# Ranking routed rows with five wide products instead of fourteen, in a kernel whose engine orders are written anew

## The chip, the cores and the metric

The kernel runs on 1 core of one Trainium2 chip. The metric is the device time of one execution in microseconds (us), lower is better. Five engines run side by side, each through its own list of instructions in order: PE (TensorE, matrix products and transposes), DVE (VectorE), ACT (ScalarE), POOL (GpSimd, which also issues the scattering DMAs) and SP (SyncE, which only issues DMAs). They wait for each other through semaphores.

## The reference, cut to what matters

Input x is 16 sequences of 512 tokens with 128 features, in fp32. Two blocks follow each other, each inside a residual with layer norms:

```
x = x + layernorm(attn(layernorm(x)))
x = x + layernorm(ffn(layernorm(x)))

attn: xz = layernorm(x) @ in_proj.T -> x_in, z (256 each)
      u = silu(conv over 4 tokens of x_in, 256 -> 256 channels)
      delta, B, C = u @ x_proj.T (1, 16, 16);  d = softplus(delta * dt_w + dt_b)
      h[t] = h[t-1] * exp(-d[t]) + B[t] u[t];  y[t] = h[t] . C[t]
      out = (y * silu(z)) @ out_proj.T + residual
ffn:  probs = softmax(x @ Wr + br) over 16 experts, the 2 largest chosen and weighed
      for each expert: y = (silu(x @ W1) * (x @ W3)) @ W2, layer norm, gamma, beta
      out = weighed sum of the two chosen experts' y
```

## The kernel before

The program has three stages. **Stage 1** does the whole first block and the routing, one sequence of 512 tokens after the other, as a pipeline: the work on one sequence is cut into some hundred small steps, and in each round ("unit") every engine does steps of several sequences. Each engine's `unit(q)` is a hand-written list of steps, and `q[j]` is the sequence that entered j rounds ago; `run_units` plays it round after round, and the engines find each other by semaphores alone (`need(eng, sem, s, per, k)`). The first and last units lack some steps. **Stage 2** is a loop over 143 tiles of 128 routed rows, each through one expert. **Stage 3** adds the two expert results per token, normalises and stores.

The steps of stage 1 that the change and the prediction touch, in the order in which one sequence meets them:

- PE's `conv(s, f, k)` are four products per half f, then ACT's `conv_out` makes u, ACT's `decay` and `decay_from_tanh` (line 746) make dec1 = exp(-d).
- POOL's `carry(s, 1)` (line 544) multiplies u by dec1 into R, and `join(s, 1)`, `join(s, 2)`, `join(s, 4)`, `join(s, 8)` (lines 564, 567) multiply neighbouring decays. `carry(s, 2)`, `carry(s, 4)`, `carry(s, 8)` go on in R, each after ACT's `r_half(s, h)` has copied the half it overwrites. PE turns these copies (`r_turn`), and `level(s, h)` multiplies them with masked Gram matrices (`gram`, `mask`); ACT's `yh_copy` takes the results.
- DVE's `fold(s, h)` (line 1095) and `gather(s, h)` (line 1107) add the levels into y, h = 8, 4, 2, 1; PE's `bc_turn(s, 1)` of the next sequence waits for `fold(s, 8)`. `decayed` (line 1113), `with_diagonal` (1119) and `gated` (1126) finish y. PE's `project_out` (1608) needs `gated` and the ranks of the sequence before.
- `attend` (line 1134), `stats_3`, `aggr_3`, `var_3` (1152) on DVE, `rstd_3` on POOL (a power, line 518), then `residual` on DVE (1170), `stats_4`, `aggr_4`, `var_4` (1188), `rstd_4` on POOL (524), `shift_4` on DVE (1194), `xf_norm` and `xf_twice` on ACT: the normalised row that is routed.
- `xf_turn`, `route` on PE, `logits`, `largest`, `where`, `choose` on DVE: one-hot matrices of the chosen experts, `chosen_b` in bf16, for the 4 tiles of 128 tokens of the sequence.
- `rank` on PE (line 1635) counts, for each token and expert, how many tokens before it chose that expert: for tile t the strictly lower triangle times tile t plus ones times every tile before it, and a fifth row block for the total. That is 14 products of 16 columns. `positions` on DVE (1245) turns this into row addresses, `address` on POOL casts them, `token` writes token numbers into the rows (it waits until the DMAs of two sequences ago have landed, since the buffer is one of two), and `send(s, t)` (594) issues two scattering DMAs for tile t.

`keep_warm(n)` on PE (line 1419) issues n products whose result nobody reads; they fill stretches in which PE would stand.

Of the kernel before, what the change touches and what calls it, by code (L numbers as in the profile page):

```python
# [5 lines left out]
P = 128  # L6
# [5 lines left out]
NT4 = SEQ // P  # L12
# [78 lines left out]
def sandwich(nc, NS, x, norm_w, norm_b, in_w, in_wT, conv_wT, conv_b, x_wT, dt_w, dt_b, out_wT, masks, blockmask, next_d, ident_d,  # L91
# [13 lines left out]
    with ctx:  # L105
# [87 lines left out]
        lower_f = sb("lower_f", [P, P])  # L193
        half = sb("half", [P, 1])

        stats1 = sb("stats1", [P, NT4, 6])
# [303 lines left out]
        def _(eng):  # L500
# [95 lines left out]

            def unit(q):
                send(q[7], 0)
                send(q[7], 1)
# [6 lines left out]
                token(q[5])  # L606
                carry(q[3], 1)
                join(q[3], 1)
                join(q[3], 2)
                address(q[6])  # L610
                join(q[3], 4)
                rstd_3(q[5])
                carry(q[3], 2)
                rstd_4(q[5])
            run_units(NS, NS + DEPTH, unit)
            eng.wait_ge(rstd4, NS)
# [58 lines left out]
        def _(eng):  # L675
            eng.dma_start(raw_w[:, :], conv_wT).then_inc(conv_w_loaded, 16)
            eng.dma_start(inner_w[:, :, :], in_w.rearrange("(m p) d -> p m d", p=P)).then_inc(conv_w_loaded, 16)
            for dst, src in ((xproj[:, :, :], x_wT.rearrange("(m p) f -> p m f", p=P)), (block_mask[:, :], blockmask),
                             (dtw[:, 0:1], dt_w[0:P, :]), (dtw[:, 1:2], dt_w[P:DI, :]),
                             (dtb[:, 0:1], dt_b[0:P].rearrange("(p o) -> p o", o=1)), (dtb[:, 1:2], dt_b[P:DI].rearrange("(p o) -> p o", o=1))):  # L680
                eng.dma_start(dst, src).then_inc(w_loaded, 16)
            eng.wait_ge(first_loaded, 16 * 5)

# [186 lines left out]

            def unit(q):
                conv_out(q[4], 1)
                r_half(q[5], 4)
                xft_copy(q[7])
                xn_full(q[3])
                rt_copy(q[5], 2)
                r_half(q[5], 8)
                xs_copy(q[4])
                rt_copy(q[5], 4)
                rt_copy(q[5], 8)  # L880
                decay(q[4])
                gram_copy(q[5])
                yh_copy(q[5], 2)
# [20 lines left out]
                xf_twice(q[6])  # L904
            run_units(NS, NS + DEPTH, unit)
# [63 lines left out]
        def _(eng):  # L969
            def keep_taps():  # L970
# [257 lines left out]
            def choose(s):  # L1228
# [26 lines left out]
            def unit(q):  # L1255
# [3 lines left out]
                expand(q[4], 1)  # L1259
                var_1(q[1])  # L1260
                shift_3(q[6])
                fold(q[5], 8)
                shift_4(q[6])
                gather(q[5], 8)
                fold(q[5], 4)
# [7 lines left out]
                odd(q[4])  # L1273
                decayed(q[5])
                logits(q[6])
                with_diagonal(q[5])
                largest(q[6])
# [5 lines left out]
                positions(q[6])  # L1283
                shift_1(q[1])
                stats_1(q[0])
                dots(q[3])
                aggr_1(q[0])
# [4 lines left out]
                var_3(q[5])  # L1292
                scan(q[4], 1)
                residual(q[5])
                expand(q[3], 0)
            run_units(NS, NS + DEPTH, unit)
# [118 lines left out]
        def _(eng):  # L1415
# [212 lines left out]
            def rank(s):  # L1628
                if s is None:
                    return  # L1630
                need(eng, chosen_ready, s, 1, 1)
                for t in range(NT4 + 1):
                    r = pB[:, 0, RANK + t * NE:RANK + (t + 1) * NE]
                    for n in range(min(t + 1, NT4)):
                        i = eng.matmul(r, (lower_b if n == t else ones_b)[:, :], chosen_b[:, n, :], start=n == 0, stop=n == min(t, NT4 - 1))
                i.then_inc(rank_mm, 1)

            def unit(q):
                diag_turn(q[5])
                gram(q[5], 4)  # L1640
                xf_turn(q[7])
                gram(q[5], 2)
                r_turn(q[5], 2)
                x_turn(q[3])
                route(q[7])
                project_state(q[4])
                r_turn(q[5], 4)
                r_turn(q[5], 8)
                delta_turn(q[4])
                conv(q[3], 0, 0)  # L1650
                level(q[5], 2)
                gram(q[5], 8)
                r16_turn(q[5], 0)
                conv(q[3], 0, 1)
# [20 lines left out]
                conv(q[3], 1, 2)  # L1675
                odd_turn(q[4])
                conv(q[3], 1, 3)
            run_units(NS, 17, unit)
            diag_turn(12)
            gram(12, 4)  # L1680
            xf_turn(10)
            gram(12, 2)
            r_turn(12, 2)
            x_turn(14)
            route(10)
            project_state(13)
            r_turn(12, 4)
            r_turn(12, 8)
            delta_turn(13)
            conv(14, 0, 0)  # L1690
            level(12, 2)
            gram(12, 8)
            r16_turn(12, 0)
            conv(14, 0, 1)
# [21 lines left out]
            odd_turn(13)  # L1716
            conv(14, 1, 3)
            diag_turn(13)
            gram(13, 4)
            xf_turn(11)  # L1720
            gram(13, 2)
            r_turn(13, 2)
            x_turn(15)
            route(11)
            project_state(14)
            r_turn(13, 4)
            r_turn(13, 8)
            delta_turn(14)
            conv(15, 0, 0)
            level(13, 2)  # L1730
            gram(13, 8)
            r16_turn(13, 0)
            conv(15, 0, 1)
# [21 lines left out]
            odd_turn(14)  # L1755
            conv(15, 1, 3)
            diag_turn(14)
            gram(14, 4)
            xf_turn(12)
            gram(14, 2)  # L1760
            r_turn(14, 2)
            route(12)
            project_state(15)
            r_turn(14, 4)
            r_turn(14, 8)
            delta_turn(15)
            level(14, 2)
            gram(14, 8)
            r16_turn(14, 0)
            eng.wait_ge(dec1_ready, 2 * NS - 1)  # L1770
            keep_warm(1)
            rank(12)
# [13 lines left out]
            bc_turn(15, 0)  # L1786
            keep_warm(5)
            bc_turn(15, 1)
            odd_turn(15)
            diag_turn(15)  # L1790
            keep_warm(4)
            gram(15, 4)
            xf_turn(13)
            gram(15, 2)
            r_turn(15, 2)
            route(13)
            keep_warm(2)
            r_turn(15, 4)
            r_turn(15, 8)
            level(15, 2)  # L1800
            keep_warm(5)
            gram(15, 8)
            r16_turn(15, 0)
            keep_warm(1)
            rank(13)
# [11 lines left out]
            from_state(15, 1)  # L1817
            keep_warm(14)
            xf_turn(14)
            keep_warm(2)  # L1820
            route(14)
            keep_warm(15)
            rank(14)
            keep_warm(4)
            project_out(15)
            keep_warm(36)
            xf_turn(15)
# [3 lines left out]
            rank(15)  # L1831
            keep_warm(14)
            eng.wait_ge(lg_read, NS)
# [6 lines left out]
            i.then_inc(cols_mm, 1)  # L1840
            keep_warm(40)

# [92 lines left out]
```

## Time and profile before

| what | before |
|---|---|
| median of 3 runs | 993.47 us (992.59 to 995.46) |
| the profiled execution, its own time | 995.43 us |
| its span, first to last instruction | 993.60 us |
| busy: PE, DVE, ACT, POOL | 948.8, 730.8, 694.4, 630.6 us |
| stage 1, until the first expert product | 536.9 us |
| stage 2, the tile loop | some 408 us |
| mean granted TensorE clock | 0.977 |

The profiled execution took 1.83 us beside its span. Times in the rows below count from the span's start. A granted clock of 1.00 is 2.4 GHz, 0.50 is 1.2 GHz. PE's busy share of 95% holds fillers too, and a matmul's end is modelled, so the share alone does not say that PE is the bound.

### The profile page before, as it was taken

What the parts mean: (1) busy time and instruction counts of PE and PEld (TensorE: products, weight loads), DVE (VectorE), ACT (ScalarE), POOL (GpSimd) and SP (SyncE); (2) the same over time, 40 slices, a digit from 0 to 9 for tenths busy, and PEclk for the clock granted to TensorE, in tenths of its full rate; (3) what the DMA queues carried; (4) which work ended last, traced back from release to release, by engine and by line L of the source; (5) the groups of instructions that cost most, each with busy time, mean ns of one, the idle gap of its engine ahead of it and who ended that gap; (6) DMA issues with size and microseconds to landing.
All of it is one profiled execution on the core that took longest, in us unless ns stands there. A gap on an engine that the chain in (4) does not pass through costs nothing.

```text
span 993.6 us, 26836 instructions
## 1 busy us (share of the span) xinstructions
PE 948.8 (95%) x7297; PEld 837.5 (84%) x7297; DVE 730.8 (74%) x2523; ACT 694.4 (70%) x1358; POOL 630.6 (63%) x813
## 2 busy tenths in 40 slices
PE   7999999999999999998879999999999999999984
PEld 4777887787777777888768999999999999999941
DVE  2378988899999998888731777777777777777646
ACT  3777778777778777675213788777778777787426
POOL 2345777778777777776442666666666666576637
PEclk9999999999999999999888999999999999999988
DMA  4001223211111111101663511111111111111094
GB/s 133 12 12 33 92 91 97 67 55 42 54 52 52 49 38 40 36 31 44 253 259 103 187 47 50 49 50 50 46 47 48 48 49 48 43 54 49 12 332 175
DMA packets 54160, 75.26 MB, mean 76 GB/s; under 512 B 11103, under 2 KB 32865, under 8 KB 53376
## 3 DMA queue, kind: packets, MB, share of 16 engines
q1 hardware_dynamic: 42784, 54.87, 17.5%
q0 software_dynamic: 8672, 16.93, 4.8%
q10 hardware_dynamic: 2560, 1.75, 0.6%
q8 instruction: 64, 1.05, 0.4%
q14 instruction: 80, 0.66, 0.2%
HBM read 47.09 MB, written 27.41 MB: 75 GB/s over the span
## 4 chain that ended last, share of the span: by engine, by line
PE 67%; POOL 10%; DVE 9%; issue 7%; DMA 3%; ACT 2%; SPq 1%; another core or an unknown queue 1%; POOLq 0%; DVEq 0%; ACTq 0%
PE pA L1859 11%; PE pR L1859 11%; PE pA L1448 8%; PE pB L1867 5%; PE pY L1867 5%; PE pY L1562 4%; PE pB L1474 3%; POOL chosen_scratch L636 2%; PE pY L1530 2%; PE pR L1546 2%; DVE x L1170 2%; PE pB L1608 2%; PE pR L1572 1%; POOL ers L626 1%; PE pB L1851 1%
## 5 line engine op out<-in xcount | busy, mean ns | idle before, releaser
L636 POOL DMA_INDIRECT chosen_scratch<-yo,got_id x143 | 146.9, 1027 | 93.7 <-issue 87.9
L938 ACT ACTIVATE stage<-w_sb 128x1024 f32 x143 | 151.2, 1057 | 59.4 <-issue 59.4
L594 POOL DMA_INDIRECT slots_scratch<-xrow,send_at x128 | 149.9, 1171 | 36.0 <-issue 32.9
L1334 DVE TENSOR_TENSOR hidT<-pR,sil 128x512 f32<-128x512 f32 x143 | 98.9, 692 | 85.3 <-ACT sil L933 60.2
L1859 PE MATMUL pA<-xsT,stage 128*128 128x128 f32 x1144 | 152.0, 276 | 0.4 <-ACT xsT L922 0.4
L1859 PE MATMUL pR<-xsT,stage 128*128 128x128 f32 x1144 | 152.0, 276 | 0.0
L1859 PEld LDWEIGHTS pA<-xsT,stage 128*128 128x128 f32 x1144 | 140.0, 193 | 0.6 <-ACT xsT L922 0.6
L1859 PEld LDWEIGHTS pR<-xsT,stage 128*128 128x128 f32 x1144 | 139.9, 193 | 0.0
L1448 PE MATMUL pA<-xn,taps 128*128 128x512 f32 x256 | 129.8, 593 | 1.0 <-ACT xn L699 1.0
L626 POOL TENSOR_TENSOR ers<-eve,neg_half 128x1 f32<-128x1 f32 x143 | 81.7, 571 | 54.2 <-DVE eve L1346 32.6
L933 ACT ACTIVATE sil<-pA 128x512 f32<-128x512 f32 x143 | 85.4, 597 | 27.6 <-PE pA L1859 23.2
L544 POOL TENSOR_TENSOR R<-R,dec 128x512 f32<-128x512 f32 x48 | 62.8, 1309 | 31.6 <-ACT Rh L797 31.0
L1867 PE MATMUL pB<-w_sb,hidT 128*128 x576 | 76.2, 275 | 0.0
L1867 PE MATMUL pY<-w_sb,hidT 128*128 x568 | 75.0, 275 | 0.0
L1867 PEld LDWEIGHTS pB<-w_sb,hidT 128*128 128x128 f32 x576 | 70.1, 192 | 0.2 <-issue 0.2
L928 ACT ACTIVATE wb<-gb,got 128x128 f32 x143 | 57.5, 402 | 17.6 <-issue 5.7
L1867 PEld LDWEIGHTS pY<-w_sb,hidT 128*128 128x128 f32 x568 | 69.1, 192 | 0.0
L1419 PE MATMUL pA<-ident 128*128 128x128 f32 x422 | 56.9, 295 | 0.7 <-issue 0.7
L1419 PEld LDWEIGHTS pA<-ident 128*128 128x128 f32 x422 | 54.6, 210 | 1.3 <-issue 1.3
L1562 PEld LDWEIGHTS pY<-G,RT 128*128 128x128 f32 x384 | 49.4, 197 | 7.1 <-issue 6.9
L1562 PE MATMUL pY<-G,RT 128*128 128x128 f32 x384 | 52.5, 281 | 0.0
L1448 PEld LDWEIGHTS pA<-xn,taps 128*128 128x128 f32 x256 | 40.8, 191 | 13.7 <-issue 13.7
(195 smaller groups left out, 2127.8 us busy)
## 6 DMA issues: line engine op xcount, KB each, us to landing
got<-slots_scratch SPq DMA_DIRECT2D x143, 65.0 KB, 1.9
w_sb<-chosen_scratch SPq DMA_DIRECT2D x16, 512.0 KB, 5.4
w_sb<-in_w_dram SPq DMA_DIRECT2D x1, 6144.0 KB
xin<-in_x_dram SPq DMA_DIRECT2D x16, 256.0 KB
xr<-in_x_dram SPq DMA_DIRECT2D x16, 256.0 KB, 3.0
x_scratch<-x SPq DMA_DIRECT2D x16, 256.0 KB
w_sb<-in_w_dram SPq DMA_DIRECT2D x4, 1024.0 KB
fx<-x_scratch SPq DMA_DIRECT2D x1, 4096.0 KB
```

Source lines behind the costliest of these rows:

```text
L544: eng.tensor_tensor(halves(R[:, :, :], h)[:, :, 0:h], src, pairs(decs(s, h))[:, :, 1:2].broadcast_to([P, SEQ // h, h]), ALU.mult).then_inc ...
L594: eng.indirect_dma_start(slots_d, bass.IndirectOffsetOnAxis(ap=send_at[:, s % 2, k, t:t + 1], axis=0), xrow[:, s % 2, k, t, :], None).then ...
L626: eng.tensor_tensor(ers[:, q % 2:q % 2 + 1], eve[:, q % 2:q % 2 + 1], neg_half[:, 0:1], ALU.pow).then_inc(epow, 1)
L636: eng.indirect_dma_start(chosen_d, bass.IndirectOffsetOnAxis(ap=got_id[:, j % NGOT:j % NGOT + 1], axis=0), yo[:, q, :], None, bounds_check ...
L933: eng.activation(sil[:, p, :], pA[:, p, :], ACT.Silu).then_inc(sil_ready, 1)
L938: eng.activation(stage[:, j % NSTAGE, :, :].rearrange("p k f -> p (k f)"), w13_sb[:, bass.ds(e, 1), :, :].rearrange("p o k f -> p (o k f)" ...
L1334: eng.tensor_tensor(hidT[:, p, :], pR[:, p, :], sil[:, p, :], ALU.mult).then_inc(hid_ready, 1)
L1419: eng.matmul(pA[:, 1, 0:P], w, w, start=True, stop=True)
L1448: i = eng.matmul(pA[:, f, :], taps[:, k, tile(f)], xn[:, s % 2, w], start=k == 0, stop=k == TAPS - 1)
L1562: i = eng.matmul(pY[:, BANK[h], (2 * m + g) * P:(2 * m + g + 1) * P], RT[:, AT[h], g, m, :], G[:, AT[h], g, :], start=True, stop=True)
L1859: i = eng.matmul(out[:, j % 2, tile(c)], stage[:, j % NSTAGE, k, tile(c)], xsT[:, j % 2, :], start=True, stop=True)
L1867: i = eng.matmul((pB, pY)[p][:, 1, 0:D], hidT[:, p, tile(c)], w2_sb[:, c, bass.ds(e, 1), :].rearrange("p o d -> p (o d)"), start=c == 0, s ...
```

## The change

1. `rank` is five products of 80, 64, 48, 32 and 16 columns that add up in one PSUM row. For it `chosen_b` gets a fifth tile of zeros in front (one more DVE memset at the start).
2. Every engine's `unit` list is in another order, and the lists that were written out for PE's last units follow it. PE: `odd_turn` and the last `conv` product open the unit instead of closing it (the same place in the stream), `r_turn(2)` comes before the Gram products, `project_state` before `route`, `diag_turn` after `route`, `r_turn(4)` after the first product of `conv`. ACT: `xf_twice` goes to the next unit's start, `yh_copy(2)` ahead of `decay`, `rt_copy(4)` behind it, `r_odd` and `weights` earlier.
3. POOL: `send(0)` stands between `rstd_3` and `carry(2)`, `rstd_4` before `send(1)`; `address` is ahead of `carry(1)` and `token` behind `join(1)`.
4. POOL's last steps are written out by hand: half of the sends of sequence 14 stand before `rstd_3(15)`, and `token(15)` behind `rstd_4(15)`.
5. Fillers: most counts near the end of stage 1 changed, the largest from 36 to 46 before `xf_turn(15)` and from 40 to 50 before the tile loop.
6. ACT does one Silu of a constant before it waits for its first input.

```diff
+            eng.activation(sil_first[:, :], neg_half[:, 0:1], ACT.Silu)
             eng.wait_ge(first_loaded, 16 * 5)
...
-        chosen_b = sb("chosen_b", [P, NT4, NE], bf16)
+        chosen_b = sb("chosen_b", [P, NT4 + 1, NE], bf16)
...
-                for t in range(NT4 + 1):
-                    r = pB[:, 0, RANK + t * NE:RANK + (t + 1) * NE]
-                    for n in range(min(t + 1, NT4)):
-                        i = eng.matmul(r, (lower_b if n == t else ones_b)[:, :], chosen_b[:, n, :], start=n == 0, stop=n == min(t, NT4 - 1))
+                eng.matmul(pB[:, 0, RANK:TOTAL + NE], ones_b[:, :], chosen_b[:, :, :], start=True, stop=False)
+                eng.matmul(pB[:, 0, RANK:TOTAL], lower_b[:, :], chosen_b[:, 1:NT4 + 1, :], start=False, stop=False)
+                for k in range(2, NT4 + 1):
+                    i = eng.matmul(pB[:, 0, RANK + k * NE:TOTAL + NE], ones_b[:, :], chosen_b[:, 1:NT4 + 2 - k, :], start=False, stop=k == NT4)
                 i.then_inc(rank_mm, 1)
...
-            keep_warm(36)
+            keep_warm(46)
             xf_turn(15)
...
-            keep_warm(40)
+            keep_warm(50)
```

POOL in the middle of stage 1, one round of the kernel before, from `rstd_3` (rs3) on; R with dec2, dec4 and dec8 are the carries, slots_scratch the sends:

```order
L518 TENSOR_TENSOR rs3<-ve3,neg_half 128x4
L544 TENSOR_TENSOR R<-R,dec2 128x256x2
L524 TENSOR_TENSOR rs4<-ve4,neg_half 128x4
L594 DMA slots_scratch<-xrow,send_at 133248x130 x4
L544 TENSOR_TENSOR R<-R,dec4 128x128x4
L594 DMA slots_scratch<-xrow,send_at 133248x130 x2
L544 TENSOR_TENSOR R<-R,dec8 128x64x8
```

The same stretch of the changed kernel:

```order
L519 TENSOR_TENSOR rs3<-ve3,neg_half 128x4
L595 DMA slots_scratch<-xrow,send_at 133248x130 x2
L545 TENSOR_TENSOR R<-R,dec2 128x256x2
L525 TENSOR_TENSOR rs4<-ve4,neg_half 128x4
L595 DMA slots_scratch<-xrow,send_at 133248x130 x2
L545 TENSOR_TENSOR R<-R,dec4 128x128x4
L595 DMA slots_scratch<-xrow,send_at 133248x130 x2
L545 TENSOR_TENSOR R<-R,dec8 128x64x8
```

Two DMA issues moved in between `rstd_3` and `carry(2)`, and only two stand ahead of `carry(4)`.

DVE in the middle of stage 1, before, from the end of `scan` on: `residual` (x), `expand` (BC), `stats_4`, `aggr_4`, `var_4`, `expand`, `shift_3`, `fold(8)`, `shift_4`, `gather(8)`:

```order
L1170 SCALAR_TENSOR_TENSOR x<-at,rs,xr 128x128 x4
L1026 TENSOR_TENSOR BC<-xs,block_mask 128x512
L982 BN_STATS stats<-x 128x6 x4
L988 BN_AGGR mv<-stats 128x2 x4
L1188 TENSOR_SCALAR ve<-mv 128x4
L1026 TENSOR_TENSOR BC<-xs,block_mask 128x512
L1158 SCALAR_TENSOR_TENSOR shift<-mv,rs 128x4
L1095 TENSOR_TENSOR y_both<-pY,dec 128x64x8
L1194 SCALAR_TENSOR_TENSOR shift<-mv,rs 128x4
L1107 TENSOR_TENSOR y_both<-y_both,Yh 128x64x8
```

The same stretch of the changed kernel:

```order
L1050 TENSOR_TENSOR BC<-xs,block_mask 128x512
L1194 SCALAR_TENSOR_TENSOR x<-at,rs,xr 128x128 x4
L1006 BN_STATS stats<-x 128x6 x4
L1012 BN_AGGR mv<-stats 128x2 x4
L1212 TENSOR_SCALAR ve<-mv 128x4
L1050 TENSOR_TENSOR BC<-xs,block_mask 128x512
L1182 SCALAR_TENSOR_TENSOR shift<-mv,rs 128x4
L1119 TENSOR_TENSOR y_both<-pY,dec 128x64x8
L1131 TENSOR_TENSOR y_both<-y_both,Yh 128x64x8
L1218 SCALAR_TENSOR_TENSOR shift<-mv,rs 128x4
```

The first `expand` now stands ahead of `residual`, and `shift_4` behind `gather(8)`.

POOL at the end of stage 1, before, from `token(15)` (xrow<-tokid) and `address(14)` on:

```order
L575 COPY xrow<-tokid 128x8
L582 CAST send_at<-pos 128x8
L518 TENSOR_TENSOR rs<-ve,neg_half 128x4
L524 TENSOR_TENSOR rs<-ve,neg_half 128x4
L594 DMA slots_scratch<-xrow,send_at 133248x130 x8
```

The same end in the changed kernel, from `address(14)` on:

```order
L583 CAST send_at<-pos 128x8
L595 DMA slots_scratch<-xrow,send_at 133248x130 x4
L519 TENSOR_TENSOR rs<-ve,neg_half 128x4
L595 DMA slots_scratch<-xrow,send_at 133248x130 x2
L525 TENSOR_TENSOR rs<-ve,neg_half 128x4
L595 DMA slots_scratch<-xrow,send_at 133248x130 x2
L576 COPY xrow<-tokid 128x8
```

`token(15)` moved from ahead of `rstd_3(15)` to behind all sends of sequence 14.

## Rows read from the trace of the kernel before

**Rows 1.** Busy time by stretch: length, PE, PEld, DVE, ACT, POOL, PEclk, DMA.

```profile
92.35:174.61 82.26, 82.26 (x602) 67.16 (x602) 74.09 (x253) 65.19 (x137) 61.40 (x60) 1.00 0.27 85
174.61:202.56 27.95, 27.65 (x202) 22.17 (x202) 25.14 (x84) 21.98 (x47) 20.58 (x21) 1.00 0.26 84
202.56:402.26 199.70, 195.88 (x1402) 156.07 (x1402) 183.80 (x579) 153.32 (x316) 150.21 (x148) 1.00 0.14 45
402.26:429.92 27.66, 27.49 (x199) 22.16 (x198) 24.20 (x74) 20.13 (x43) 21.32 (x21) 1.00 0.15 43
429.92:536.90 106.98, 89.97 (x694) 84.88 (x694) 63.40 (x231) 34.64 (x74) 56.56 (x59) 0.87 0.40 145
```

**Rows 2.** Timeline of an early unit (start, us, engine, instruction, [idle before <-releaser]).

```profile
119.40 1.22 DVE L1113 TENSOR_TENSOR y_both<-y_both,dec 128x1024 f32<-128x1024 f32 x1
...
127.03 0.23 DVE L1245 TENSOR_TENSOR place<-pB,running 128x64 f32<-128x64 f32 x1 [1.20 <-PE pB L1635]
...
135.49 1.14 DVE L1170 SCALAR_TENSOR_TENSOR x<-at,rs,xr 128x128 f32<-128x128 f32 x4
...
136.30 2.09 POOL L544 TENSOR_TENSOR R<-R,dec 128x512 f32<-128x512 f32 x1 [1.06 <-ACT Rh L797]
```

**Rows 3.** Timeline of a late unit: POOL, DVE, PE.

```profile
316.68 1.16 POOL L544 TENSOR_TENSOR R<-R,dec 128x512 f32<-128x512 f32 x1
...
333.66 1.29 POOL L544 TENSOR_TENSOR R<-R,dec 128x512 f32<-128x512 f32 x1 [0.26 <-ACT Rh L797]
337.82 1.39 POOL L524 TENSOR_TENSOR rs<-ve,neg_half 128x4 f32<-128x4 f32 x1 [2.87 <-DVE ve L1188]
339.39 1.57 POOL L594 DMA_INDIRECT slots_scratch<-xrow,send_at  x1 [0.18 <-issue]
341.26 1.04 POOL L594 DMA_INDIRECT slots_scratch<-xrow,send_at  x1 [0.30 <-issue]
...
316.99 1.93 DVE L1113 TENSOR_TENSOR y_both<-y_both,dec 128x1024 f32<-128x1024 f32 x1
...
333.44 2.19 DVE L1170 SCALAR_TENSOR_TENSOR x<-at,rs,xr 128x128 f32<-128x128 f32 x4 [0.28 <-POOL rs L518]
335.55 0.68 DVE L1026 TENSOR_TENSOR BC<-xs,block_mask 128x512 f32<-128x512 f32 x1
...
339.30 0.63 PE L1495 MATMUL pY<-ident,BC 128*128 128x128 f32 x4 [0.55 <-DVE y_both L1095]
```

**Rows 4.** The chain that ended last, in that unit: start, us, what.

```profile
320.12 0.86 PE pA L1448 x2
...
323.77 0.34 PE pB L1635 x14
...
327.36 1.15 ACT dec L746
```

**Rows 5.** Timeline of the start, ACT.

```profile
9.71 1.28 ACT L690 ACT_TABLE_LOAD   x1 [9.71 <-DVE shift L1014]
```

**Rows 6.** Timeline of the end of stage 1: DVE, POOL, PE.

```profile
466.26 0.22 DVE L1245 TENSOR_TENSOR place<-pB,running 128x64 f32<-128x64 f32 x1 [1.10 <-PE pB L1635]
...
497.24 0.17 DVE L1152 TENSOR_SCALAR ve<-mv 128x4 f32<-128x4 f32 x1
...
516.74 0.23 DVE L1245 TENSOR_TENSOR place<-pB,running 128x64 f32<-128x64 f32 x1 [5.29 <-remote]
...
498.57 0.20 POOL L575 COPY xrow<-tokid 128x8 f32<-128x8 f32 x1 [8.90 <-DMA slots_scratch<-xrow,send_at]
...
498.86 1.04 POOL L518 TENSOR_TENSOR rs<-ve,neg_half 128x4 f32<-128x4 f32 x1
...
494.32 9.34 PE L1419 MATMUL pA<-ident 128*128 128x128 f32 x72
505.73 0.66 PE L1617 MATMUL pB<-ident,xrow 128*128 128x128 f32 x4 [2.07 <-ACT xrow L842]
...
536.23 0.30 PE L1851 MATMUL pB<-ident,got 128*128 128x128 f32 x1 [1.39 <-DMA got<-slots_scratch]
```

More of the change, by code:

```diff
@@ L597, in unit @@
             def unit(q):
+                rstd_3(q[6])
                 send(q[7], 0)
+                carry(q[4], 2)
+                rstd_4(q[6])
                 send(q[7], 1)
@@ L605, in unit @@
                 join(q[4], 8)
-                token(q[5])
+                address(q[6])
                 carry(q[3], 1)
                 join(q[3], 1)
+                token(q[5])
                 join(q[3], 2)
-                address(q[6])
                 join(q[3], 4)
[L612 to L615, printed above, removed]
+            run_units(NS, 20, unit)
+            rstd_3(14)
+            send(13, 0)
+            rstd_4(14)
+            send(13, 1)
+            send(13, 2)
+            send(13, 3)
+            address(14)
+            send(14, 0)
+            send(14, 1)
+            rstd_3(15)
+            send(14, 2)
+            rstd_4(15)
+            send(14, 3)
+            token(15)
+            address(15)
+            send(15, 0)
+            send(15, 1)
+            send(15, 2)
+            send(15, 3)
             eng.wait_ge(rstd4, NS)
@@ L978, in keep_taps @@
                 eng.memset(ones_b[:, :], 1.0).then_inc(lower_ready, 1)
+                eng.memset(chosen_b[:, 0:1, :], 0.0).then_inc(lower_ready, 1)
             def bn_stats(src, stats, moments):
@@ L1293, in unit @@
                 scan(q[4], 1)
+                expand(q[3], 0)
                 residual(q[5])
-                expand(q[3], 0)
             run_units(NS, NS + DEPTH, unit)
@@ L1717, in _ @@
             conv(14, 1, 3)
-            diag_turn(13)
[L1719 to L1726, printed above, removed]
+            r_turn(13, 2)
+            gram(13, 4)
+            gram(13, 2)
+            xf_turn(11)
+            x_turn(15)
+            project_state(14)
+            route(11)
+            diag_turn(13)
             r_turn(13, 8)
+            level(13, 2)
             delta_turn(14)
             conv(15, 0, 0)
-            level(13, 2)
+            r_turn(13, 4)
+            r16_turn(13, 0)
             gram(13, 8)
-            r16_turn(13, 0)
             conv(15, 0, 1)
@@ L1756, in _ @@
             conv(15, 1, 3)
-            diag_turn(14)
[L1758 to L1763, printed above, removed]
+            r_turn(14, 2)
+            gram(14, 4)
+            gram(14, 2)
+            xf_turn(12)
+            project_state(15)
+            route(12)
+            diag_turn(14)
+            r_turn(14, 8)
+            level(14, 2)
+            delta_turn(15)
             r_turn(14, 4)
-            r_turn(14, 8)
-            delta_turn(15)
-            level(14, 2)
+            r16_turn(14, 0)
             gram(14, 8)
-            r16_turn(14, 0)
             eng.wait_ge(dec1_ready, 2 * NS - 1)
-            keep_warm(1)
+            keep_warm(3)
             rank(12)
@@ L1786, in _ @@
             bc_turn(15, 0)
-            keep_warm(5)
+            keep_warm(6)
             bc_turn(15, 1)
             odd_turn(15)
-            diag_turn(15)
[L1791 to L1798, printed above, removed]
+            r_turn(15, 2)
+            keep_warm(6)
+            gram(15, 4)
+            gram(15, 2)
+            xf_turn(13)
+            keep_warm(2)
+            route(13)
+            diag_turn(15)
             r_turn(15, 8)
             level(15, 2)
-            keep_warm(5)
+            r_turn(15, 4)
+            keep_warm(2)
+            r16_turn(15, 0)
             gram(15, 8)
-            r16_turn(15, 0)
-            keep_warm(1)
+            keep_warm(3)
             rank(13)
@@ L1817, in _ @@
             from_state(15, 1)
-            keep_warm(14)
+            keep_warm(16)
             xf_turn(14)
```

78 lines of the change are left out of this document (41 added, 37 removed).

## The prediction, made before the changed kernel ran

> **What bounds the kernel now.** I read the page first (PE 95% busy), then the busy time by stretch, then the timelines of one early and one late unit of stage 1, the chain that ended last, and the timelines of the start and of the end of stage 1. The diff touches nothing in stages 2 and 3 but the fillers ahead of the tile loop, so stage 1 decides.
>
> The busy times by stretch show two paces in one and the same loop [rows 1]. The first three full units take 82.26 us, 27.42 each, and PE is busy in all of it: PE's own list is the bound. The seven units from 202.56 on take 199.70, 28.53 each, with the same 200 PE records per unit (602 / 3, 1402 / 7); PE has gaps there. DVE's busy time rises from 24.70 (74.09 / 3) to 26.26 (183.80 / 7) per unit, though it runs the same instructions. Over the twelve units from 92.35 to 429.92 the mean is 28.13 (337.57 / 12).
>
> The two timelines say which instructions grew. `decayed` takes 1.22 early [rows 2] and 1.93 late, where it starts at 316.99 while POOL's `carry(4)` runs from 316.68 to 317.84 [rows 3]. `residual` takes 1.14 early [rows 2] and 2.19 late, where it starts at 333.44 and `carry(2)` runs beside it from 333.66 [rows 3]. These are 0.71 and 1.05 us, more than the 1.56 by which DVE grew. Early, `carry(2)` starts at 136.30, when `residual` (135.49) is nearly done, and it is POOL that is long, 2.09 against 1.29 [rows 2, 3]. So a DVE instruction that reads two tiles and a POOL carry hold each other up.
>
> In the late unit the chain runs from ACT's `decay_from_tanh` at 327.36 [rows 4] through POOL's `carry(1)`, `join` and `rstd_3` to `residual`, which waits 0.28 for `rstd_3`, then through `expand` and `fold(8)` to PE's `bc_turn` at 339.30, which has stood 0.55 [rows 3, 4]. PE then leads back to the next `decay_from_tanh`. One turn of this loop is one unit, 28.53, and it is 1.1 longer than PE's list.
>
> **The change part by part.** The sum is made against the profiled execution, 995.43 (span 993.60), which is 1.96 above the median of 993.47; I take the difference over to the median.
>
> *Five products.* Fourteen take 0.34 us [rows 4], 24 ns each. Two passes of 512 columns of a convolution take 0.86 [rows 4], 0.84 ns per column and pass; at that, 14 x 16 columns would be 0.19, so columns are not what is paid now. Five products cost at least 5 x 24 ns = 0.12 and at most 240 columns x 0.84 ns = 0.20. I take 0.16 and save 0.18 per unit; the added zero tile and memset are one small DVE instruction at the start. The Trainium skill (TensorE: Matmul & The Clock Gate, "Wait — 56ns, not 53.3ns?") says that matmuls never start closer together than about 25 ns, however few columns they have, and that wide ones go at the array's clock; an estimate from it is 33 + 27 + 3 x 25 = 135 ns, which would save 0.03 us more per unit. The trace agrees with the floor (24 ns).
>
> PE's list so becomes 27.42 - 0.18 = 27.24 us. The rest of PE's order moves steps by at most some 2 us inside the unit and adds none.
>
> *POOL's and DVE's order in the loop.* `send(0)`, two issues of 1.57 and 1.04 with 0.18 and 0.30 around them, 3.09 in all [rows 3], now stands between `rstd_3` and `carry(2)`. `residual` starts when `rstd_3` ends and takes 1.14, so it is over before `carry(2)` can begin: 1.05 less on the loop. `expand` (0.60 until the next starts, 335.55 to 336.15) goes ahead of `residual`, into the wait for `rstd_3`: up to 0.60 less. `token` comes into the loop behind `join(1)`, some 0.2 more. The loop becomes 28.53 - 1.05 - 0.60 + 0.20 = 27.08, below PE's 27.24. `decayed` is on no part of it that waits, but DVE gains its 0.71 if `carry(4)`, now behind one pair of issues instead of two, falls elsewhere; it will meet `fold(1)` or `gather(1)` and cost up to the same there. I take nothing for that. PE's list is then the bound in all twelve units: 12 x (28.13 - 27.24) = **-10.7 us**. Bounds: 0.18 x 12 = -2.2 with the loop as it is, -10.9 with the cheapest ranks.
>
> *What the move could cost.* `rstd_4` now waits for POOL to finish the pair and `carry(2)`. In the late unit POOL stood 2.87 ahead of `rstd_4`, waiting for `var_4` [rows 3], and the pair is 3.09: 0.2 late at most. `shift_4` waits for it, but now behind `gather(8)` as well, 0.7 later than before. So nothing is added; the cover gone, each us that `rstd_4` is late stands on DVE, with all folds behind it.
>
> *Early Silu.* ACT loads a function table for 1.28 us at 9.71, when the first shift is ready and everything waits for the first norm [rows 5]. The listing of the changed kernel has one table load, ahead of the Silu, and none at the first norm; ACT is idle until 9.71. **-1.3 us**, bounds 0 and -1.28. The filling of the pipeline up to 92.35 I leave at zero, with 1.5 either way, since each step there runs once.
>
> *End of stage 1* (429.92 to 536.90, 106.98 us [rows 1]). First, `place(13)` stands 1.10 for `rank` [rows 6], which is late because `carry(4)` waits behind two pairs of sends; with one pair in an idle place it is not: -1.1, bounds 0 and -2. Second, `rstd_3(15)` starts at 498.86, because `token(15)` ahead of it waits 8.90 for sends to land, though `var_3` was done at 497.41 [rows 6]: -1.4 by the new place of `token(15)`. But the filler before `xf_turn(15)` grows by 10 (20 passes). It ran 72 passes in 9.34 (0.13 each) and PE then stood 2.07 [rows 6]; 20 more are 2.6, so 0.5 + 1.4 = 1.9 would be lost again. Net +0.5, bounds -1.4 and +1.9. Third, the filler ahead of the tile loop grows likewise by 20 passes, 2.6 at the same price against an idle 1.39 [rows 6]: +1.2, bounds 0 and +1.5. Fourth, `place(15)` waits 5.29 with a releaser that the view does not name [rows 6]; it waits for the ranks alone. No row says how much of it hangs on the count of products: bounds 0 and -3.4 (9/14 of 5.29); I take -1.5. End: -1.1 + 0.5 + 1.2 - 1.5 = **-0.9**, bounds -6.8 and +3.4.
>
> Sum: -10.7 - 1.3 - 0.9 = -12.9: 982.5 in a profiled execution, **980.6** as a median.
>
> **The rivals.**
>
> *The late pace stays* (chance 0.17): the loop finds another collision and twelve units stay at 28.13 less the ranks' 0.18 at best. For it: the early pace, too, was lost at 174.61 for no cause in the program [rows 1], and three carries still run beside two-input DVE work. The Trainium skill (SBUF — State Buffer, "Who interferes with whom") says that a DVE instruction with two SBUF inputs and a GpSimd instruction that reads SBUF exclude each other for the whole instruction, whichever starts first. The trace agrees in size (1.05 and 0.71 beside carries of 1.29 and 1.16 [rows 3]). By rows: one such hold of 1.05 on the loop makes it 28.13. Against it: the hold on `residual` cannot recur unless `send(0)` is not ready. Time: 993.47 - 2.2 - 1.3 - 0.9 = 989.1.
>
> *Gain lost in the fillers* (0.10): late pace stays and the end costs its upper bound, +3.4: 993.47 - 2.2 - 1.3 + 3.4 = 993.4, no change.
>
> *Slower: `shift_4` stops DVE* (0.13). If `carry(2)` and `rstd_4` behind the pair come a whole pair late, DVE stands 3.09 at `shift_4` in each unit. DVE's unit early is 24.70 busy and, of 2.72 idle, 1.20 is the wait for ranks [rows 2]; so 27.42 - 1.20 + 3.09 = 29.3, twelve units +14.2, and 993.47 + 14.2 - 2.2 = 1005.5. It decides when the stand exceeds 2.1 us (27.42 - 1.20 + 2.1 = 28.32, where 12 x 0.19 pays the start's and the end's gain). Against it: POOL stood 2.87 in that place [rows 3].
>
> **How the numbers follow.** The forecast, PE's list as the bound in most units, gets 0.60, its own range 975 to 986 (the end's bounds, and up to 0.4 us per unit of leftover waits). About 0.3%, 3 us, is what a measurement of this kernel can tell from no change. Faster: 0.60 + 0.17 = 0.77; within: 0.10; slower: 0.13. The range 972 to 991 takes in the late pace's 989.1 and, below, the sum with the cheapest ranks and the end's lower bound (980.6 - 0.2 - 5.9 = 974.5) and the start's 1.5; it leaves out the no-change and slower cases.
>
> **What would show it.** In the stretch of the twelve units each should be 27.2 to 27.3 with PE busy throughout; `residual` 1.14 and never beside `carry(2)`; five rank products near 0.16; no table load ahead of the first norm, which starts about 9.7; `rstd_3(15)` right after `var_3`; PE's wait before `xf_turn(15)` and the first tile gone. I am wrong if units stay above 28, if `shift_4` shows a wait of a us or more on `rstd_4`, or if the end of stage 1 grows.

## The result, and the profile after

The changed kernel takes 976.92 us, median of 8 runs (976.1 to 978.06), against 993.88 (991.94 to 996.78): a ratio of 0.983, 95% interval 0.982 to 0.984, 17.0 us less. The profiled execution took 976.99, its span is 975.20. Cut at the same instructions, the two spans differ like this (the profiled execution of before, 995.43, is 1.6 above its median, so the parts add up to 18.4 and not 17.0):

| stretch | before | after | forecast | measured |
|---|---|---|---|---|
| to `project_out(1)` | 100.72 | 98.33 | -1.3 | -2.39 |
| twelve units, to `project_out(13)` | 337.83 | 326.09 | -10.7 | -11.74 |
| end of stage 1, to the first `x_t` | 97.68 | 99.16 | -0.9 | +1.48 |
| tile loop, to the last `down` | 401.59 | 400.11 | 0 | -1.48 |
| stage 3 | 55.78 | 51.51 | 0 | -4.27 |

Busy time by stretch (columns as in [rows 1]): six units, the end of stage 1, and stage 3, of the changed kernel.

```profile
207.40:370.70 163.30, 163.30 (x1149) 132.80 (x1148) 150.47 (x504) 129.49 (x270) 124.15 (x126) 1.00 0.16 48
424.42:523.58 99.16, 84.52 (x644) 80.34 (x643) 56.73 (x206) 28.67 (x62) 49.41 (x53) 0.90 0.44 156
923.69:975.20 51.51, 36.97 (x157) 21.77 (x155) 29.55 (x163) 23.45 (x64) 32.59 (x43) 0.90 0.65 245
```

PE is busy in all of 163.30 us: 27.22 per unit, where [rows 1] had 28.53. DVE's busy time is 25.08 per unit, not 26.26. The late pace is gone.

Timeline of the ranks in such a unit, then of POOL and DVE around `rstd_3`, `residual` and the carries (columns as in [rows 2]).

```profile
314.59 0.20 PE L1657 MATMUL pB<-chosen_b,ones_b 128*128 128x80 bf16 x1
314.63 0.19 PE L1658 MATMUL pB<-chosen_b,lower_b 128*128 128x64 bf16 x1
314.66 0.22 PE L1660 MATMUL pB<-chosen_b,ones_b 128*128 128x48 bf16 x3
314.74 0.64 PE L1596 MATMUL pR<-ident,R 128*128 128x128 f32 x4
...
323.58 1.07 POOL L595 DMA_INDIRECT slots_scratch<-xrow,send_at  x1 [0.20 <-issue]
324.96 0.97 POOL L595 DMA_INDIRECT slots_scratch<-xrow,send_at  x1 [0.30 <-issue]
325.96 1.30 POOL L545 TENSOR_TENSOR R<-R,dec 128x512 f32<-128x512 f32 x1
327.38 1.42 POOL L525 TENSOR_TENSOR rs<-ve,neg_half 128x4 f32<-128x4 f32 x1
333.23 1.47 POOL L545 TENSOR_TENSOR R<-R,dec 128x512 f32<-128x512 f32 x1 [1.65 <-ACT Rh L820]
337.14 1.24 POOL L545 TENSOR_TENSOR R<-R,dec 128x512 f32<-128x512 f32 x1
...
324.23 1.13 DVE L1194 SCALAR_TENSOR_TENSOR x<-at,rs,xr 128x128 f32<-128x128 f32 x4
329.21 0.15 DVE L1218 SCALAR_TENSOR_TENSOR shift<-mv,rs 128x4 f32<-128x4 f32 x1
332.99 0.69 DVE L1131 TENSOR_TENSOR y_both<-y_both,y_odd 128x512 f32<-128x512 f32 x1
334.86 1.25 DVE L1137 TENSOR_TENSOR y_both<-y_both,dec 128x1024 f32<-128x1024 f32 x1
336.17 1.25 DVE L1143 TENSOR_TENSOR y_both<-y_both 128x1024 f32<-128x1024 f32 x1
```

The product behind the ranks starts 0.15 us after their first (314.59 to 314.74), for 0.34 [rows 4]. `residual` (L1194) takes 1.13 and is over at 325.36, before `carry(2)` begins at 325.96; in [rows 3] it took 2.19 beside it. `shift_4` (L1218) waits for nothing. New to look at are the last rows of each engine: `gather(1)` (L1131) begins 0.24 us ahead of `carry(4)` (333.23), and `with_diagonal` (L1143) 0.97 ahead of `carry(8)` (337.14). Both are at their usual length; how narrow that is, an experiment below shows.

The first norm: it starts at 9.51 with no table load ahead. Before, the load of [rows 5] stood there and the norm began at 11.01, 1.5 us later.

```profile
9.51 1.65 ACT L713 ACTIVATE xb<-xin,shift,rs 128x128 f32<-128x128 f32 x4 [2.99 <-DVE shift L1038]
```

The end of stage 1, which was longer in this profile: timelines of POOL and DVE around `rstd_3(15)` (L519), then of PE and SP around the first tile.

```profile
477.98 0.98 POOL L595 DMA_INDIRECT slots_scratch<-xrow,send_at  x1 [0.94 <-POOL send_at L583]
481.18 0.96 POOL L595 DMA_INDIRECT slots_scratch<-xrow,send_at  x1 [2.22 <-issue]
482.44 0.96 POOL L595 DMA_INDIRECT slots_scratch<-xrow,send_at  x1 [0.30 <-issue]
483.71 0.95 POOL L595 DMA_INDIRECT slots_scratch<-xrow,send_at  x1 [0.31 <-issue]
484.69 1.04 POOL L519 TENSOR_TENSOR rs<-ve,neg_half 128x4 f32<-128x4 f32 x1
...
481.03 0.17 DVE L1176 TENSOR_SCALAR ve<-mv 128x4 f32<-128x4 f32 x1
485.76 1.14 DVE L1194 SCALAR_TENSOR_TENSOR x<-at,rs,xr 128x128 f32<-128x128 f32 x4 [4.56 <-POOL rs L519]
...
504.67 2.77 PE L1443 MATMUL pA<-ident 128*128 128x128 f32 x22
508.51 0.40 PE L1443 MATMUL pA<-ident 128*128 128x128 f32 x2 [1.07 <-issue]
512.81 10.93 PE L1443 MATMUL pA<-ident 128*128 128x128 f32 x73 [0.34 <-issue]
523.58 0.27 PE L1878 MATMUL pB<-ident,got 128*128 128x128 f32 x1
...
517.20 8.14 SPq L472 DMA_DIRECT2D got<-slots_scratch  x8
```

`var_3(15)` is done at 481.20, but POOL is in the four issues of `send(14, 0)` and `send(14, 1)`, with a pause of 2.22 among them, until 484.66; `rstd_3(15)` is 3.5 us late. Later the load of the first `got` tile is issued at 517.20, and PE is in its filler until 523.58, 6.4 us on; before, the first `x_t` came 1.9 behind its load (issued at 534.34) and had waited 1.39 for it [rows 6].

How long this end takes differs between executions. The kernel without the early Silu (below) has the same end, with `rstd_3(15)` 3.5 us late as well; there it took this (busy time by stretch, to be held against the 99.16 above):

```profile
425.80:520.22 94.42, 79.07 (x643) 74.83 (x643) 56.74 (x206) 28.68 (x62) 49.54 (x53) 0.96 0.45 162
```

The granted clock was 0.96 for 0.90. Over the seven profiles whose kernels have this order of POOL's last steps and 100 passes of filler, the length is 94.4 to 99.2. So the +1.48 of the table is one execution's, and does not tell what the change does to the end.

Stage 3 is not changed. Its first pairs, timeline of PE, the kernel before and then the changed one:

```profile
951.75 3.78 PE L1890 MATMUL pA<-w_sb,ident 128*128 128x512 f32 x4 [3.20 <-DMA w_sb<-chosen_scratch]
```

```profile
935.96 1.98 PE L1917 MATMUL pA<-w_sb,ident 128*128 128x512 f32 x4 [1.55 <-DMA w_sb<-chosen_scratch]
```

Before, PE stood 3.20 for a load and then took 3.78 for four passes, and the granted clock was 0.65 (951.70 to 960.00); after, 1.55 and 1.98, and 1.00 (935.90 to 945.00). The same code took 51.2 in the profile of the old order with five products (below), so I do not count these 4.3 us to the change.

### The profile page after: what moved, and what is told of

It reads as the page before. It is cut to its first block, busy times and chain, and to the rows that moved or that the text cites. A ratio compares the mean times of both kernels' runs of the same rounds, so it can differ in the third digit from the quotient of the medians.

```text
span 975.2 us, 26657 instructions
## 1 busy us (share of the span) xinstructions
PE 941.0 (96%) x7207; PEld 834.9 (86%) x7207; DVE 722.8 (74%) x2524; ACT 689.2 (71%) x1358; POOL 619.5 (64%) x813
## 4 chain that ended last, share of the span: by engine, by line
PE 79%; DVE 7%; POOL 6%; issue 5%; DMA 1%; ACT 1%; POOLq 0%; DVEq 0%; SPq 0%; ACTq 0%
PE pA L1886 11%; PE pR L1886 11%; PE pA L1472 11%; PE pB L1894 5%; PE pY L1894 5%; PE pY L1586 4%; PE pA L1443 3%; PE pB L1498 3%; PE pB L1632 3%; PE pA L1487 3%; PE pY L1622 3%; POOL chosen_scratch L656 2%; PE pY L1605 2%; PE pY L1554 2%; PE pR L1570 2%
## 5 line engine op out<-in xcount | busy, mean ns | idle before, releaser
L961 ACT ACTIVATE stage<-w_sb 128x1024 f32 x143 | 151.2, 1057 | 55.8 <-issue 55.7
L595 POOL DMA_INDIRECT slots_scratch<-xrow,send_at x128 | 134.6, 1051 | 35.3 <-issue 31.3
L1443 PE MATMUL pA<-ident 128*128 128x128 f32 x476 | 64.3, 295 | 3.9 <-issue 3.9
L1443 PEld LDWEIGHTS pA<-ident 128*128 128x128 f32 x476 | 61.2, 209 | 5.0 <-issue 4.8
L1586 PE MATMUL pY<-G,RT 128*128 128x128 f32 x384 | 51.5, 278 | 0.0
L1383 DVE SCALAR_TENSOR_TENSOR yo<-yg,erw,wb 128x128 f32<-128x128 f32 x143 | 49.0, 343 | 1.3 <-POOL erw L649 1.2
```

The source lines that it names most:

```text
L595: eng.indirect_dma_start(slots_d, bass.IndirectOffsetOnAxis(ap=send_at[:, s % 2, k, t:t + 1], axis=0), xrow[:, s % 2, k, t, :], None).then ...
L961: eng.activation(stage[:, j % NSTAGE, :, :].rearrange("p k f -> p (k f)"), w13_sb[:, bass.ds(e, 1), :, :].rearrange("p o k f -> p (o k f)" ...
L1443: eng.matmul(pA[:, 1, 0:P], w, w, start=True, stop=True)
L1586: i = eng.matmul(pY[:, BANK[h], (2 * m + g) * P:(2 * m + g + 1) * P], RT[:, AT[h], g, m, :], G[:, AT[h], g, :], start=True, stop=True)
```

## The experiments

Ratios are to the kernel before on the same chip (993.66 to 995.29 in the three sets). The edits are cut to the lines that matter.

**Five products alone**, in the kernel before:

```
-    for t in range(NT4 + 1): ... (lower_b if n == t else ones_b) ...
+    ... the five products, chosen_b with its zero tile, as in the change
```

> The kernel before with nothing but the five wide products and their zero tile. Loop theory: the late pace of 28.5 us per unit is set by the loop ACT, POOL, residual, expand, fold(8), PE, in which the ranks have no part; so the late units stay at 28.4 to 28.6 us with residual at about 2.2 us beside carry(2), and the time is 991.5 to 994, at most 2.5 us below the kernel before (0.18 in a few units and the end's 1.5). Rival, ranks theory: the ranks, or PE's late signal behind fourteen small products, set the late pace; then most of the units' 11.7 us comes back here, the units take 27.2 to 27.5, and the time is 981 to 985.

Measured: 988.03 (984.2 to 992.65), ratio 0.993, 0.991 to 0.995: 7 us less, between the theories. The profiled execution is the shortest of the nine. In it the early units take 27.21; the late pace is there (`residual` and `decayed` long as in [rows 3]), but at 28.15, not 28.59 (seven units, 210.11 to 407.18, against 211.09 to 411.22). Of these 0.44 us the shorter list gives 0.21; the other 0.23 I could not assign. Timeline of DVE at `place(15)`, and of POOL's last send ahead of it:

```profile
507.61 0.95 POOL L594 DMA_INDIRECT slots_scratch<-xrow,send_at  x1 [0.30 <-issue]
...
509.91 0.23 DVE L1246 TENSOR_TENSOR place<-pB,running 128x64 f32<-128x64 f32 x1 [4.90 <-remote]
```

`place(15)` waits 4.90 with five products too, and begins 1.3 us after POOL's last send. So five products alone do not shorten its wait.

**Fourteen products** in the changed kernel:

```
-    ... the five products
+    ... the fourteen of before, reading chosen_b[:, n + 1, :]
```

> The changed kernel with the old fourteen rank products, everything else as changed. If PE's list is the bound and the ranks are only 0.18 us per unit of it: units of 27.35 us, 16 x 0.18 = 2.9 at most, 979 to 980.5. Rival, ranks theory: the fourteen products bring the late signal back, place waits over 1 us and the units go back above 28; 986 to 991.

Measured: 978.73, ratio 0.983, 0.981 to 0.985. Busy time of six units, and timelines of PE at the last four products and of DVE at `place`:

```profile
208.90:373.40 164.50, 164.50 (x1202) 134.00 (x1202) 149.92 (x505) 129.63 (x270) 124.22 (x126) 1.00 0.17 48
```

```profile
316.94 0.24 PE L1660 MATMUL pB<-chosen_b,ones_b 128*128 128x16 bf16 x4
...
317.84 0.23 DVE L1269 TENSOR_TENSOR place<-pB,running 128x64 f32<-128x64 f32 x1 [0.97 <-PE pB L1660]
```

27.42 per unit, and PE is busy in all of it. So in the new order the products are worth 0.20 us per unit, the ratio stays 0.983, and all that is left of the gain comes from the other edits; alone, in the old order, the same products had brought 7 us. `place` begins 0.66 after the recorded end of the last product, and nothing is longer for it.

**`send(0)` back** behind `rstd_4`, in the changed kernel:

```
     rstd_3(q[6])
-    send(q[7], 0)
     carry(q[4], 2)
     rstd_4(q[6])
+    send(q[7], 0)
```

> The changed kernel with send(0) of the loop put back behind rstd_4, so that carry(2) again follows rstd_3 at once; the end of GpSimd's order stays as changed. Loop theory: residual meets carry(2) again and takes 2.1 to 2.2 us where they meet; with expand still ahead of residual the loop is 27.08 + 1.05 = 28.1, so units take 27.5 to 28.1 and the time is 981 to 988. Rival, no loop: PE's list has slack enough elsewhere, the units stay at 27.2 and the time within 1.5 us of 976.9.

Measured: 984.68, ratio 0.990, 0.988 to 0.992. Groups of DVE by line over 200 us (busy, mean ns of one | idle before):

```profile
L1194 DVE SCALAR_TENSOR_TENSOR x<-at,rs,xr 128x128 f32<-128x128 f32 x28 | 15.6, 615 | 0.0
L1137 DVE TENSOR_TENSOR y_both<-y_both,dec 128x1024 f32<-128x1024 f32 x7 | 13.5, 1928 | 0.0
```

`residual` (four instructions of 615 ns, 2.2 us in all) and `decayed` (1.93) are back at their late lengths of [rows 3], and units take 28.05 instead of 27.21. One moved pair of issues does this.

**`send(0)` moved alone**, in the kernel before:

```
-    send(q[7], 0)
     send(q[7], 1)
     ...
     rstd_3(q[5])
+    send(q[6], 0)
     carry(q[3], 2)
```

> The kernel before with one step moved in GpSimd's loop: send(0) stands between rstd_3 and carry(2). Nothing else is changed. Loop theory: residual goes back to 1.14 us, the loop becomes 28.53 - 1.05 = 27.48, about PE's own 27.42; the units take 27.4 to 27.7, and the time is 984 to 989. Rival, ranks theory: the late pace stays, 992 to 995. Third: rstd_4 comes too late for the old order of DVE, where shift_4 stands ahead of gather(8); then shift_4 shows a wait on rstd_4 of 0.5 us or more in each unit and the gain shrinks below 5 us.

Measured: 995.41, ratio 1.000, 0.999 to 1.001. Units take 28.6. Groups of DVE by line:

```profile
L1119 DVE TENSOR_TENSOR y_both<-y_both 128x1024 f32<-128x1024 f32 x8 | 15.9, 1982 | 0.0
L1107 DVE TENSOR_TENSOR y_both<-y_both,y_odd 128x512 f32<-128x512 f32 x7 | 10.7, 1529 | 0.2
L1170 DVE SCALAR_TENSOR_TENSOR x<-at,rs,xr 128x128 f32<-128x128 f32 x28 | 8.0, 348 | 0.4
```

The late pace stayed, as the rival had it, but not for the rival's reason. `residual` is short again (348 ns each), as the loop theory says, and `shift_4` hardly waits (1.0 us in seven units). But `with_diagonal` (L1119, 1.98) and `gather(1)` (L1107, 1.53) became long: the later carries now meet them. The loss moved, and its sum stayed.

**VectorE's order as before**, in the changed kernel (unit of DVE only):

```
-    gather(q[5], 8)
     shift_4(q[6])
+    gather(q[5], 8)
     ...
-    expand(q[3], 0)
     residual(q[5])
+    expand(q[3], 0)
```

(and `var_1`, `logits` and `dots` in their old places)

> The changed kernel with VectorE's order within a unit as before (expand behind residual, shift_4 ahead of gather(8), logits ahead of with_diagonal), the other engines as changed. Lock theory: in the changed kernel gather(1) starts 0.24 us ahead of carry(4), so GpSimd waits and not VectorE; in the kernel with only send(0) moved it starts 0.31 behind, and then gather(1) takes 1.53 in place of 0.70 and with_diagonal 1.98 in place of 1.25. expand behind residual puts gather(1) 0.6 later, behind carry(4): both get long again, units take 27.9 to 28.6 us, and the time is 985 to 993. Rival, PE's list is the bound with room to spare: units of 27.2, 976 to 978.

Measured: 985.47, ratio 0.991, 0.989 to 0.993; units 27.93. Timelines of POOL's `carry(4)` and `carry(8)` and of DVE's `gather(1)` and `with_diagonal`:

```profile
338.83 1.27 POOL L545 TENSOR_TENSOR R<-R,dec 128x512 f32<-128x512 f32 x1 [1.08 <-ACT Rh L820]
342.82 1.23 POOL L545 TENSOR_TENSOR R<-R,dec 128x512 f32<-128x512 f32 x1
...
339.13 1.52 DVE L1131 TENSOR_TENSOR y_both<-y_both,y_odd 128x512 f32<-128x512 f32 x1
343.15 1.98 DVE L1143 TENSOR_TENSOR y_both<-y_both 128x1024 f32<-128x1024 f32 x1
```

Now the carries begin first, by 0.30 and 0.33, and DVE is the one that waits; in the changed kernel DVE began first by 0.24 and 0.97, and `carry(4)` took 1.47. So VectorE's order decides 0.7 us per unit. The `expand` behind `residual` puts `gather(1)` some 0.5 later against `carry(4)` (from 0.24 ahead to 0.30 behind); that it alone does this, and not another step of this edit, was not run. The Trainium skill (SBUF — State Buffer, "Who interferes with whom") says that the order of issue decides which of the two is blocked. The trace agrees: the same pair costs DVE 0.83 (1.52 for 0.69) when the carry is first, and POOL some 0.2 when it is second.

**ScalarE's order**, and **PE's order, as before**, in the changed kernel (the unit of one engine each; for ACT `rt_copy(4)` stands ahead of `rt_copy(8)` again, for PE `r_turn(4)` ahead of `r_turn(8)` and `gram(4)` ahead of `r_turn(2)`).

> The changed kernel with ScalarE's order within a unit as before, the other engines as changed. Lock theory: r_half(4), for which carry(4) waits, stands in the same place in both orders, so gather(1) still starts first and nothing is held; units of 27.2 to 27.4, 976.5 to 979. Rival: the new order works only as a whole; units above 27.9, over 985.

> The changed kernel with PE's order within a unit as before (its written-out end as changed), the other engines as changed. Lock theory: VectorE's folds and the carries keep their places; units of 27.2 to 27.5, 976.5 to 980.5. Rival: the new order works only as a whole; units above 27.9, over 985.

Measured: 999.36, ratio 1.007 (1.004 to 1.009), and 1011.35, ratio 1.017 (1.015 to 1.020). My forecast failed both times, and the rival (the order works only as a whole, over 985) held. With ACT's old order no DVE instruction is held (`residual`, `decayed`, `gather(1)` and `with_diagonal` have their short lengths), but PE waits for `RT`, which ACT now writes in another order than PE reads it (groups of PE by line, 200 us):

```profile
L1596 PE MATMUL pR<-ident,R 128*128 128x128 f32 x52 | 8.2, 280 | 7.6 <-ACT RT L827 7.6
```

The 200 us hold six of these waits, 1.27 each; units take some 28.9, 1.7 longer, and the other 0.4 is not assigned. With PE's old order it waits 0.74 before the logits and 0.73 for `RT`, and the clock falls (busy time by stretch, a slow unit in three pieces and the unit behind it):

```profile
349.70:368.50 18.80, 18.25 (x118) 14.02 (x117) 17.68 (x57) 15.23 (x33) 13.44 (x14) 1.00 0.20 57
368.50:375.00 6.50, 6.31 (x38) 6.07 (x39) 6.18 (x23) 2.20 (x5) 5.76 (x5) 0.74 0.07 22
375.00:380.40 5.40, 4.67 (x38) 3.79 (x38) 1.31 (x6) 3.92 (x8) 1.60 (x3) 1.00 0.09 28
380.40:407.60 27.20, 27.20 (x194) 22.12 (x193) 25.09 (x84) 21.58 (x45) 20.63 (x21) 1.00 0.13 40
```

30.70 us: the waits are 1.47, and 6.50 us at a mean granted clock of 0.74 cost up to 1.7 (6.50 x 0.26). From 380.40 on PE plays its written-out end, which this kernel has in the changed order, and the unit takes 27.20, with no wait: both orders in one execution.

**No early Silu:**

```
-    eng.wait_ge(const_ready, CONSTS)
-    eng.activation(sil_first[:, :], neg_half[:, 0:1], ACT.Silu)
```

> The changed kernel without the early Silu, and with nothing else taken out. Table theory: one function-table load of 1.28 us comes back ahead of the first norm, so the time rises by 1.3 us, to 978.2. Rival: the whole 2.4 us by which the twelve units begin earlier hang on the early Silu; then 979.3. Third: the load is covered by the first loads of x, no change within 0.5 us.

Measured: 978.49, ratio 0.983, 0.981 to 0.986; the ratio cannot tell it from the changed kernel. In its profile the table load is back (9.59, 1.28) and the first norm starts at 10.88, 1.37 later; `project_out(1)` is at 99.71, 1.38 later. But in the next kernel, which has the Silu and the norm at 9.31, it is at 99.61: the filling of the pipeline differs by more than a us between executions. The six runs of the kernel without the Silu lie between 973.1 and 980.3.

**`rstd_3(15)` one pair sooner** (and `rstd_4(15)` with it), **less filler ahead of the tile loop**, **both**, and **a little less filler** (`keep_warm(44)`, with `rstd_3(15)` sooner):

```
     send(14, 0)
-    send(14, 1)
     rstd_3(15)
-    send(14, 2)
+    send(14, 1)
     rstd_4(15)
+    send(14, 2)
     send(14, 3)
...
-    keep_warm(50)
+    keep_warm(36)
```

> The changed kernel with rstd_3(15) one pair of sends sooner in GpSimd's written-out end: send(14, 0), rstd_3(15), send(14, 1), rstd_4(15), send(14, 2), send(14, 3). End theory: var_3(15) to rank(15) to the last send is what the first tile waits for; rstd_3(15) then starts about 482.1 rather than 484.7 in a profile, and the time falls by 2.5 us, to 974.4. Rival: the filler of PE ahead of the tile loop, or the sends of sequence 14, set the start of the tiles; then 976 to 977.5.

> The changed kernel with 72 passes of filler ahead of the tile loop in place of 100. Filler theory: the got tile lands 2.0 us after its issue, as in the profile of the kernel before, but PE is in the filler for 6.5 us after the issue; 28 fewer passes free it in time, and the first x_t follows its load by 2.0 to 2.5 us: 4 us less, 973, or 974.5 if the first tiles then run at half the clock, which cost 1.5 in the kernel before. Rival: the fillers are not what holds the first tile, 976.4 to 977.4, with the first x_t still over 5 us behind its load.

> The changed kernel with both: rstd_3(15) one pair of sends sooner and 72 passes of filler ahead of the tile loop. If the two losses are separate links of one chain they add up: 2.5 + 4 = 6.5 us less than the changed kernel, 970.4 (971.9 with first tiles at half the clock). If one hides the other, 973 to 974.

> The changed kernel with rstd_3(15) one pair of sends sooner and 88 passes of filler ahead of the tile loop. With 100 passes this stood at 971.9, with 72 at 973.3. Filler theory in its weak form: what the earlier first tile gains is lost again as waits of the next tiles; 970.5 to 973. Strong form: 12 passes fewer bring 1.5 us; 970.4.

Measured: 971.89 (ratio 0.977, 0.974 to 0.979), 976.19 (0.983, 0.980 to 0.985), 973.29 (0.979, 0.977 to 0.981), 972.88 (0.978, 0.976 to 0.981). Timelines of the first kernel, DVE and POOL:

```profile
482.58 0.17 DVE L1176 TENSOR_SCALAR ve<-mv 128x4 f32<-128x4 f32 x1
...
482.84 1.04 POOL L519 TENSOR_TENSOR rs<-ve,neg_half 128x4 f32<-128x4 f32 x1 [0.79 <-DVE ve L1176]
```

`rstd_3(15)` now follows `var_3` at once. This kernel has the lowest median of all, 0.994 of the changed one (0.977 / 0.983). Its 5 us, against a forecast of 2.5, is more than this step explains: its end of stage 1 took 93.1, 6.1 less than in the changed kernel's profile but only 1.3 less than in that without the Silu. With the short filler in both kernels the same edit brought 2.9 (976.19 to 973.29). The two edits do not add up: 973.29 is the forecast for one hiding the other, and 88 passes (972.88) gain nothing more.

The filler did what I said at its place and paid nothing. Timeline of PE in the kernel with 72 passes, at the first tile and in stage 3:

```profile
517.10 0.30 PE L1878 MATMUL pB<-ident,got 128*128 128x128 f32 x1 [1.24 <-DMA got<-slots_scratch]
...
932.22 1.73 PE L1917 MATMUL pA<-w_sb,ident 128*128 128x512 f32 x2 [3.23 <-DMA w_sb<-chosen_scratch]
```

The first `x_t` waits for its load again and comes 2.2 us behind it. But the tile loop took 401.2 for 400.1, and stage 3 54.7 for 51.5, PE standing 3.23 and then at 0.87 us per pass. In all eight profiles with 100 passes the tile loop took 400.1 and stage 3 51.1 to 51.5, in the six with fewer 400.4 to 401.6 and 51.2 to 55.8. The loop's times do not overlap; whether the filler has a part in stage 3, or those loads came late by chance, stays open.

## Why the prediction was right, and which steps were not

The side, the range and the likeliest case held: 976.9 against 980.6, range 972 to 991. That the three stretches of the sum come to -12.65 in the two profiles, for -12.9, is luck: they are off by -1.1, -1.0 and +2.4. By its own steps:

*Five products*: 0.18 per unit forecast, 0.20 to 0.21 measured (27.42 to 27.21 and 27.22). The estimate of 135 ns from the Trainium skill (TensorE: Matmul & The Clock Gate, "Wait — 56ns, not 53.3ns?"), which saves 0.205, fits the units' saving better than the 0.16 I took; from their first to the next product the five take 0.15, between the two.

*POOL's and DVE's order in the loop*: PE is the bound in all units, as forecast, and -11.7 for -10.7. The mechanism, `residual` and `carry(2)` holding each other, is shown by the kernel with `send(0)` put back. But one sentence fell short: `decayed` "will meet `fold(1)` or `gather(1)` and cost up to the same there. I take nothing for that." Moving `send(0)` alone makes such meetings, of `gather(1)` and of `with_diagonal`, and gains nothing; what saves the change is VectorE's new order, in which `gather(1)` begins 0.24 us ahead of `carry(4)`. I put that down to `expand` ahead of `residual`, which I had counted as 0.6 on the loop and not as what decides this. I also had PE's order as one that "adds none" and did not weigh ACT's; undone alone, either costs more than 20 us; part of that is shown as waits of PE for what ACT writes (1.27 and 1.47 us per unit).

*What the move could cost*: `rstd_4` is not late and `shift_4` does not wait; neither the slower rival nor the late pace came.

*Early Silu*: -1.3 forecast, the norm starts 1.4 to 1.5 sooner. The other 1 us of the start is within what the filling differs from run to run.

*The end*: -0.9 forecast, +1.5 in the profile, where by my own sign ("if the end of stage 1 grows") I am wrong; but the same end was 3.3 shorter than before in the kernel without the Silu, so its sign is not settled. The steps can be judged all the same, and several failed.

The first, `place(13)`, -1.1: its wait is gone, but so it is with five products under the old sends and with fourteen under the new, so the two pairs of sends that I named are not shown to be its cause.

The second: "`rstd_3(15)` starts at 498.86, because `token(15)` ahead of it waits [...] -1.4 by the new place of `token(15)`": I looked at what was taken away ahead of `rstd_3(15)` and did not count the four issues of `send(14, 0)` and `send(14, 1)` that were put there: 484.69 instead of 481.2, 3.5 us late where it was 1.45 late before [rows 6]. The filler before `xf_turn(15)`, +1.9: no loss, PE still stood 3.00 there, since `rstd_3(15)` was late.

The third, the filler before the tile loop, +1.2: the first tile was held by more, 4.5 us in this profile (6.4 between load and `x_t` for 1.9; without the Silu 4.0), and the runs say that nothing is won by taking it out.

The fourth, `place(15)`, -1.5, for which I let its wait hang on the count of products: the wait fell from 5.29 to 1.41 (499.13, 0.44 us behind the first product), more than my bound, but the kernel with five products alone still waits 4.90. Those two long waits end 1.3 us behind a run of sends; in the changed kernel the sends were over by 492.17, before the ranks began. That points to the sends and not to the products.

*Not in the sum*: stage 3 and the tile loop, -5.8 between the two profiles, in code that did not change but for the filler. The nearer size of the total is so the -17.0 of the medians, against -12.9.

## What to carry to other kernels

Where two engines hold each other up, list every meeting of a carry with a two-input VectorE instruction, with who comes first and by how much: taking one meeting away only shows the next, and 0.3 us decide which engine waits. An order over several engines is one object: undo one engine's part of it and it can be slower than where it began. And where a step is moved ahead in a hand-written order, count each DMA issue that now stands before it. Last, a stretch that runs once per execution wants more than one profile: the same end of stage 1 took 94.4 in one and 99.2 in another.

## What the runs showed of the hardware

In the changed order `place` begins 0.66 us behind the recorded end of the last of fourteen small products (317.18), and 0.04 behind that of five wide ones (314.88 and 314.92). But the count is not what decides: in seven late units of the kernel before it begins 0.04 behind the last of fourteen too (at 324.15 for 324.11). `place(15)` begins 1.3 us after POOL's last send in a row in one kernel that has five products. What delays PE's signal there, no run here settles. PE also issued its filler in single passes with pauses of 1.05 to 1.07 us while POOL's sends ran (508.51 above), though it reads only `ident`, which had long been there.

In PE's old order two waits of 0.74 and 0.73 us in a unit went with a stretch at a lower clock, unit after unit (0.94 over the unit shown and over the one ahead of it); the kernel before, with one wait of 0.55, kept 1.00 [rows 1, 3], and so did ScalarE's old order, with one wait of 1.27 (334.74 to 363.68).
